# Eight-core macaron layer: the second block's variance, the first groups and the start's loads in another order

## The chip, the cores and the metric

The kernel runs on the 8 cores of one Trainium2 chip. Each core works on two of the 16 sequences by itself; no data passes between cores. The metric is the device time of the slowest core in microseconds (us): 2771.95 us, the median of three runs (2770.78 to 2772.46). The profile is of one more execution that took 2772.54 us, and the times of the trace are counted from the start of its slowest core's span.

## The reference, cut to what matters

```python
x = x + 0.5 * ffn(layernorm(x))
x = x + attention(layernorm(x))          # 8 heads, causal, with an RMS norm of its own
x = x + 0.5 * ffn(layernorm(x))

def ffn(x):                              # x: 2048 x 1024 for each sequence
    lt = x[1:17]                         # 16 early tokens: 8 "even" rows, 8 "odd" rows
    m1, m2 = products of even and odd rows, shaped like W1 and W2
    h = gelu(x @ (W1 + scale * m1).T + b1)        # 4096 wide
    return h @ (W2 + scale * m2).T + b2
```

So the weights of a feed-forward layer depend on the first tokens of the normalized sequence. They must be put together on the chip, slab by slab, after the norm of the first block of 512 tokens.

## The kernel before, in words

Everything is kept transposed: channels on the 128 partitions in 8 chunks (`cc` 0 to 7), tokens along the free axis. `R` holds the residual stream of a whole sequence in f32, `xn` the normalized chunks in bf16, `arena` the gelu outputs or the heads' tensors. A feed-forward stage (`f1` ahead of attention, `f2` behind it) works on two halves of 1024 tokens, each of two blocks of 512.

*Norm of a block.* VectorE (or Pool) adds the 8 chunks (`ln_add`), ScalarE squares them (`ln_square`), TensorE turns sum and squares into mean and mean square in two PSUM banks by multiplying with a matrix of 1/1024 (`ln_mean`, `ln_square`). ScalarE squares the mean (`ln_musq`), VectorE subtracts (`ln_var`), ScalarE takes Ln and Exp (`ln_rstd`), and VectorE makes each chunk by a subtraction and a multiplication (`ln_one`, lines 983 and 989). Nearly all norms are made inside the w2 phase of the half before. A half is called fresh where that cannot be, since its first block has only just come: the first half of the first `f1`, and the first half of both `f2`. There are three fresh halves.

*Weight slabs.* One slab is 512 of the 4096 hidden columns (w1) or 128 of the outputs (w2). SyncE loads its two f32 halves into `F` (line 1346) and a broadcast row of even tokens into `ev` (line 1337); VectorE's `make` writes `wb = ev * odd + F` in four instructions for each half (line 1031), over three buffers. The first two slabs of a fresh half take their even row from a PSUM bank instead, written by TensorE (`even_row`, line 477).

*Groups.* A w1 group (q, nh) is slab q times block nh: four PSUM banks, each of 8 matmuls (line 521), and each bank is emptied by ScalarE's gelu (line 802). `quads` gives the order of the 16 groups; in a fresh half it begins with slabs 0 to 2 on block 0, and then takes the same slabs on block 1. A group's first matmul waits until all 8 chunks of its block are normalized.

What sets the order is the code of each engine's program: an engine works strictly in the order of its list and waits on semaphores. In a fresh half VectorE's list reads slab 1, slab 2, then the variance of block 1 and its chunks. On ScalarE the Ln and Exp of that variance stand ahead of the first gelu.

Of the kernel before, what the change touches and what calls it, by code (L numbers as in the profile page):

```python
# [8 lines left out]
AF = mybir.ActivationFunctionType  # L9
# [8 lines left out]
CC = 8  # L18
# [34 lines left out]
class Sig:  # L53
# [18 lines left out]
    "add", "var", "sub", "xnd", "res", "nmax", "nprod", "nneg", "recip", "hi", "lo", "comb", "take", "oaev", "mask", "tsub", "tok", "lq_ev", "addp", "ope", "resp", "resa", "wbt",  # L72
)
DMA_SIGS = ("ini", "late", "xp0", "xp1", "xp2", "xp3", "evw", "evq", "ev0", "ev1", "xs1", "xs2", "fl0", "fl1", "wc0", "wc1", "wc2", "last") + tuple(
# [201 lines left out]
def emit(tables):  # L276
# [10 lines left out]
    with contextlib.ExitStack() as ctx:  # L287
# [100 lines left out]
        def sq_place(st, n0, cc):  # L388

            if (st == "f2" and n0 < NT) or (st, n0) == ("f1", 512):  # L390
# [3 lines left out]
        def pool_sum(st, n0):  # L394

            return st == "f2" and n0 < NT

        def even_place(n):

            return ps[4] if even_on_pe(n) else ev[n % 2]  # L400
# [32 lines left out]
        def tensor_program(pe):  # L433
# [8 lines left out]
            def ln_mean(st, seq, n0):  # L442
# [3 lines left out]
                if pool_sum(st, n0):  # L446
# [7 lines left out]
            def ln_square(st, seq, n0, cc):  # L454
# [5 lines left out]
                pe.matmul(ps[b][:, :], meanb[:, :], sq_place(st, n0, cc), start=(cc == 0), stop=(cc == CC - 1)).then_inc(g["sq_mm"].sem, g["sq_mm"].up((k, cc)))  # L460
# [11 lines left out]
            def even_row(n):  # L472
# [3 lines left out]
                bank_free(4)  # L476
                pe.matmul(ps[4][:, :], ident[0:16, 0:1].broadcast_to([16, 128]),
                          lt_place(st, seq)[:, j * 512:(j + 1) * 512], start=True, stop=True).then_inc(g["even_mm"].sem, g["even_mm"].up(n))
                freed[4] = ("wbt", (n, 1))
# [27 lines left out]
            def ffn(st, seq):  # L507
                f = (st, seq)
                for ti in range(2):
                    t0 = ti * NT  # L510
                    base = USE_NO[("w1", st, seq, ti, 0)]
                    for n, (q, nh) in enumerate(quads(st, seq, ti)):
                        use = base + q
                        wt = wb[use % 3]
                        pe.wait_ge(g["xnd"].sem, g["xnd"].at((st, seq, t0 + nh * 512, CC - 1)))
                        for i in range(4):
                            bank_free(i)
                            for cc in range(CC):
                                if i == 0 and cc % 4 == 0:
                                    pe.wait_ge(g["wbt"].sem, g["wbt"].at((use, cc // 4)))  # L520
                                m = pe.matmul(ps[i][:, :], wt[:, cc * 512 + i * 128: cc * 512 + (i + 1) * 128],  # L521
                                              xsl(st, cc, t0 + nh * 512), start=(cc == 0), stop=(cc == CC - 1))
                            m.then_inc(g["h_mm"].sem, g["h_mm"].up((f, ti, q, nh, i)))
                            freed[i] = ("gelu", (f, ti, q, nh, i))
                            if i == 0 and n == 0 and even_on_pe(base + 1):
                                even_row(base + 1)
                            if n == 0 and fresh(st, seq, ti) and st == "f1":
                                ln_square(st, seq, 512, 2 * i)
                                ln_square(st, seq, 512, 2 * i + 1)
                        if n == 0 and fresh(st, seq, ti) and st == "f1":  # L530
# [895 lines left out]
```

## Time and profile before

| what | value |
|---|---|
| profiled execution, device time | 2772.54 us |
| its span on the slowest core (core 0) | 2770.8 us |
| spans of the 8 cores | 2764.8 to 2770.8 us |
| TensorE busy | 2658.2 us, 96% |
| VectorE, ScalarE, Pool busy | 1442.5, 1116.4, 221.4 us |
| share of TensorE in the chain that ended last | 92% |
| mean granted clock of TensorE, core by core | 0.984 to 0.990 |

TensorE is the engine to watch: it is busy 96% of the span, so what a change can give is in the few places where it is idle or has its lower clock. The device time is 1.7 us more than the span, for what lies around the program.

### The profile page before, as it was taken

The numbers are of one execution on the slowest core, as the hardware profiler recorded it, in microseconds if no ns is written. First come the engines' busy times: TensorE is split into PE (matmuls) and PEld (weight loads), VectorE is DVE, ScalarE is ACT, GpSimd is POOL, SyncE is SP. The second block draws the span as 40 slices with busy tenths as digits, with TensorE's granted clock in tenths as the row PEclk, the third lists the DMA queues.
The fourth block names the chain that finished last, engine by engine and source line by source line (L and its number), as shares of the span: only waits on it lengthen the run. The fifth ranks groups of instructions, "written<-read, shape, count | busy, mean of one in ns | idle before, by whom it ended". The sixth has DMA issues, their size and how long they took to land.

```text
span 2770.8 us, 40534 instructions; the slowest of 8 cores (2764.8 to 2770.8 us)
## 1 busy us (share of the span) xinstructions
PE 2658.2 (96%) x12662; PEld 1185.9 (43%) x12662; DVE 1442.5 (52%) x2268; ACT 1116.4 (40%) x1829; POOL 221.4 (8%) x376
## 2 busy tenths in 40 slices
PE   3999999999999799999999999999999997999999
PEld 1444444434444344444444444444444443444444
DVE  6457437734344554743754674474434445457433
ACT  2332332356677433233233223323666754322320
POOL 0000000011112500000000000000111133000000
PEclk7999999999999899999999999999999998999999
DMA  7556746312102344884785355442201103647644
GB/s 204 165 155 150 192 131 152 53 16 32 16 1 47 89 139 141 231 234 129 213 232 184 122 177 165 140 116 31 31 2 17 47 2 112 195 144 206 179 145 141
DMA packets 75881, 337.89 MB, mean 122 GB/s; under 512 B 8608, under 2 KB 24352, under 8 KB 42912
## 3 DMA queue, kind: packets, MB, share of 16 engines
q1 hardware_dynamic: 61216, 297.29, 37.3%
q0 software_dynamic: 14208, 37.75, 7.0%
q8 instruction: 114, 1.87, 0.3%
q14 instruction: 87, 0.71, 0.1%
q10 hardware_dynamic: 256, 0.26, 0.0%
HBM read 335.02 MB, written 17.04 MB: 127 GB/s over the span
## 4 chain that ended last, share of the span: by engine, by line
PE 92%; DVE 3%; issue 2%; DMA 1%; ACT 1%; POOL 0%; SPq 0%; DVEq 0%; ACTq 0%; POOLq 0%
PE ps L542 32%; PE ps L521 31%; PE ps L603 8%; PE ps L650 4%; PE ps L662 4%; PE ps L599 4%; PE ps L570 3%; PE ps L460 1%; PE ps L675 1%; PE ps L678 1%; DMA xn<-wall 1%; DVE wb L1031 1%; PE ps L450 1%; ACT pb L901 0%; PE ps L625 0%
## 5 line engine op out<-in xcount | busy, mean ns | idle before, releaser
L521 PE MATMUL ps<-xn,wb 128*128 128x512 bf16 x4096 | 895.7, 382 | 56.5 <-ACT arena L802 44.9
L542 PE MATMUL ps<-arena,wb 128*128 128x512 bf16 x4096 | 899.9, 379 | 0.0
L1031 DVE SCALAR_TENSOR_TENSOR wb<-ev,oddc,xn 128x512 bf16<-128x512 bf16 x976 | 664.2, 746 | 446.9 <-PE ps L521 305.2
L521 PEld LDWEIGHTS ps<-xn,wb 128*128 128x128 bf16 x4096 | 402.3, 98 | 548.1 <-issue 71.7
L542 PEld LDWEIGHTS ps<-arena,wb 128*128 128x128 bf16 x4096 | 400.7, 98 | 488.5 <-issue 9.1
L802 ACT ACTIVATE arena<-ps,small 128x512 bf16<-128x512 f32 x512 | 350.2, 687 | 514.3 <-PE ps L521 514.2
L901 ACT ACTIVATE pb<-ps,negm 128x512 bf16<-128x512 f32 (+3 forms) x640 | 370.3, 620 | 190.3 <-PE ps L650 186.9
L812 ACT ACTIVATE pb<-ps,b2half 128x512 f32<-128x512 f32 x128 | 87.9, 687 | 647.3 <-PE ps L542 647.3
L1089 DVE TENSOR_TENSOR R<-R,pb 128x512 f32<-128x512 f32 x128 | 88.6, 692 | 354.5 <-ACT pb L812 354.3
L603 PE MATMUL ps<-xn,wb 128*128 128x512 bf16 x1024 | 253.7, 383 | 0.9 <-DVE arena L1138 0.6
L650 PE MATMUL ps<-arena 128*128 128x512 bf16 (+3 forms) x640 | 220.8, 348 | 8.3 <-ACT pb L901 4.4
L662 PE MATMUL ps<-pb,arena 128*128 128x512 bf16 (+3 forms) x640 | 219.7, 347 | 8.1 <-POOL pb L1267 6.9
L603 PEld LDWEIGHTS ps<-xn,wb 128*128 128x128 bf16 x1024 | 97.9, 98 | 115.8 <-issue 12.4
L1267 POOL TENSOR_TENSOR pb<-pb,tri 128x128 bf16<-128x128 bf16 x256 | 107.1, 428 | 495.8 <-ACT pb L901 493.7
L1142 DVE CAST arena<-ps 128x512 bf16<-128x512 f32 x80 | 55.2, 690 | 146.6 <-PE ps L603 79.6
L570 PE MATMUL ps<-arena,wb 128*128 128x512 bf16 x512 | 126.9, 384 | 1.4 <-ACT pb L916 1.3
L599 PE MATMUL ps<-wb,xn 128*128 128x512 bf16 x512 | 122.6, 379 | 0.1
L726 ACT ACTIVATE sqt<-R 128x512 bf16<-128x512 f32 x144 | 82.9, 621 | 68.8 <-PE ps L460 66.0
L650 PEld LDWEIGHTS ps<-arena 128*128 128x128 bf16 x640 | 63.1, 99 | 91.9 <-issue 39.8
L1233 POOL DMA_DIRECT2D wb<-wall x16 | 12.5, 783 | 1086.0 <-PE ps L542 955.9
L662 PEld LDWEIGHTS ps<-pb,arena 128*128 128x128 bf16 x640 | 62.6, 98 | 66.2 <-issue 12.9
L1110 DVE TENSOR_TENSOR R<-R,ps 128x512 f32<-128x512 f32 x64 | 43.2, 685 | 78.7 <-PE ps L570 78.7
(97 smaller groups left out, 1388.2 us busy)
## 6 DMA issues: line engine op xcount, KB each, us to landing
xn<-wall SPq DMA_DIRECT2D x256, 1024.0 KB, 6.7
wb<-wall POOLq DMA_DIRECT2D x16, 1024.0 KB, 11.2
ev<-evd SPq DMA_DIRECT2D x122, 128.0 KB, 7.8
outT<-R POOLq DMA_DIRECT2D x24, 512.0 KB, 6.7
R<-xT SPq DMA_DIRECT2D x16, 512.0 KB, 9.7
R<-xT POOLq DMA_DIRECT2D x16, 512.0 KB, 9.1
outT<-R SPq DMA_DIRECT2D x16, 256.0 KB, 7.1
evd<-sqt ACTq DMA_DIRECT2D x5, 32.0 KB, 1.6
```

The lines of the kernel that those rows point to most:

```text
L521: m = pe.matmul(ps[i][:, :], wt[:, cc * 512 + i * 128: cc * 512 + (i + 1) * 128], xsl(st, cc, t0 + nh * 512), start=(cc == 0), stop=(cc == ...
L542: m = pe.matmul(ps[b][:, :], wt[:, k * 128:(k + 1) * 128], h_act(k // 4 + 8 * (k % 4), nh), start=(k == 0), stop=(k == HC - 1))
L570: m = pe.matmul(ps[b][:, :], wo[hh][:, fc * 1024 + oc * 128: fc * 1024 + (oc + 1) * 128], arena[:, o0:o0 + 512], start=(first and f8 == f0 ...
L599: m = pe.matmul(ps[b][:, :], xsl("at", cc, nb * 128, 128), wt[:, cc * 512:(cc + 1) * 512], start=(cc == 0), stop=(cc == CC - 1))
L603: m = pe.matmul(ps[b][:, :], wt[:, c0:c0 + 128], xsl("at", cc, nb * 512), start=(cc == 0), stop=(cc == CC - 1))
L650: pe.matmul(ps[b][:, w0:512], arena[:, k0:k0 + 128], arena[:, q0 + w0:q0 + 512], start=True, stop=True).then_inc(g["s_mm"].sem, g["s_mm"]. ...
L662: pe.matmul(ps[ob][:, w0:512], arena[:, v0:v0 + 128], pb[:, p0 + w0:p0 + 512], start=(kt == 0), stop=(kt == 4 * qb + 3)).then_inc(g["pv_mm ...
L802: act.activation(h_act(hc, nh), ps[i][:, :], AF.Gelu, bias=b1c[:, hc:hc + 1]).then_inc(g["gelu"].sem, g["gelu"].up((f, ti, q, nh, i)))
L901: act.activation(pb[:, p0 + w0:p0 + 512], ps[S_BANK[gi % 3]][:, w0:512], AF.Exp, bias=negm[:, h:h + 1]).then_inc(g["exp"].sem, g["exp"].up ...
L1031: i = dve.scalar_tensor_tensor(wb[n % 3][:, cc * 512:(cc + 1) * 512], even_place(n)[:, :], odd[:, i0 * 8 + cc: i0 * 8 + cc + 1], F[half][: ...
L1089: dve.tensor_add(rsl(oc, n0), rsl(oc, n0), evt[n % 2][:, :]).then_inc(g["res"].sem, g["res"].up((seq, st, oc, n0)))
L1267: pool.tensor_mul(pb[:, c0:c0 + 128], pb[:, c0:c0 + 128], tri[:, :]).then_inc(g["mask"].sem, g["mask"].up((seq, gi)))
```

## The change

All of it concerns the fresh halves, and most of it only the first one (`cold`: `f1`, first sequence, first half).

- **Variance of block 1.** VectorE takes it before slab 1 (in `f2`) or right behind slab 0 (in the first half), and makes block 1's chunks before slab 2.
- **Groups.** A fresh half now begins with slabs 0 and 1 on block 0, then on block 1. The groups of slab 0 go chunk by chunk over the four banks and wait for one chunk at a time; those of slab 1 go in two halves of four chunks.
- **Even rows.** Only slabs 0 and 1 of the very first half still take them from PSUM, now from two banks (5 and 4) written one behind the other. In `f2` all slabs load them from DRAM, and for slab 0 this load stands behind its two `F` loads in SyncE's list.
- **Loads at the start.** The five constant loads go from SyncE's queue to ScalarE's; the second half of slab 0's `F` load goes behind the load of block 1; each piece of block 1 gets a semaphore of its own.
- **ScalarE at the start.** It waits for the constants first, takes a one-element Ln, then squares over four slots instead of two, and copies the mean of both blocks to SBUF for Pool.
- **Pool at the start.** It adds up block 1 (seven additions, on VectorE before), and makes chunks 4, 5 and 6 of both blocks.

```diff
 def quads(st, seq, ti):
     if fresh(st, seq, ti):
-        first = [(0, 0), (1, 0), (2, 0), (0, 1), (1, 1), (2, 1)]
-        return first + [(q, nh) for q in range(3, 8) for nh in range(2)]
+        return [(0, 0), (1, 0), (0, 1), (1, 1)] + [(q, nh) for q in range(2, 8) for nh in range(2)]
+def chunk_steps(st, seq, ti, q):
+    if fresh(st, seq, ti) and q == 0:
+        return [(0, 1), (1, 2), (2, 3), (3, 4), (4, 5), (5, 6), (6, 8)]
+    if fresh(st, seq, ti) and q == 1:
+        return [(0, 4), (4, 8)]
+    return [(0, 8)]
+def cold(st, seq, n0):
+    return st == "f1" and seq == 0 and n0 < NT
+def applied_by_pool(st, seq, n0, cc):
+    return cold(st, seq, n0) and 4 <= cc < 7
 def even_on_pe(n):
-    kind, st, seq, ti, j = USES[n][0]
-    return kind == "w1" and fresh(st, seq, ti) and j < 2
+    return n < 2
...
@@ tensor_program, ffn @@
+                        for c0, c1 in steps:
+                            for i in range(4):
+                                if c0 == 0:
+                                    bank_free(i)
+                                for cc in range(c0, c1):
+                                    if i == 0 and cc % 4 == 0:
+                                        pe.wait_ge(g["wbt"].sem, g["wbt"].at((use, cc // 4)))
+                                    if i == 0 and len(steps) > 1:
+                                        done = g["xnp" if applied_by_pool(st, seq, n0, cc) else "xnd"]
+                                        pe.wait_ge(done.sem, done.at((st, seq, n0, cc)))
...
+                            if cold(st, seq, n0) and n == 0 and 1 <= c0 <= 3:
+                                for cc in ((0, 1), (2, 3), (4, 5, 6, 7))[c0 - 1]:
+                                    ln_square(st, seq, 512, cc)
+                                if c0 == 2:
+                                    ln_mean(st, seq, 512)
...
@@ vector_program, ffn @@
                     if fresh(st, seq, ti):
-                        make_slab(base + 1)
+                        if not cold(st, seq, 512):
+                            ln_var(st, seq, 512)
+                            make_slab(base + 1)
+                        else:
+                            make(base + 1, 0)
+                            ln_one(st, seq, 512, 0)
+                            make(base + 1, 1)
+                        ln_apply(st, seq, 512, 1 if cold(st, seq, 512) else 0)
                         make_slab(base + 2)
-                        ln_var(st, seq, 512)
-                        ln_apply(st, seq, 512)
...
@@ vector_program, start @@
-                for cc in range(CC):
-                    ln_one("f1", 0, 0, cc)
-                    if cc == 3:
-                        make(0, 0)
+                ln_one("f1", 0, 0, 0)
+                ln_one("f1", 0, 0, 1)
+                make(0, 0)
+                ln_one("f1", 0, 0, 2)
+                ln_one("f1", 0, 0, 3)
                 make(0, 1)
-                ln_sum("f1", 0, 512)
+                ln_var("f1", 0, 512)
+                ln_one("f1", 0, 0, 7)
...
@@ gpsimd_program @@
+            def start():
+                for j in range(7):
+                    ln_add("f1", 0, 512, j)
+                ln_apply("f1", 0, 0)
+                ln_apply("f1", 0, 512)
...
@@ scalar_program, front @@
+                for dst, src in ((meanb, consts["mean_bf"]), (cols, consts["cols_f32"]), (meanf, consts["mean_f32"]),
+                                 (ident, consts["ident_bf"]), (small, smallh)):
+                    act.dma_start(dst[:, :], src).then_inc(ini.sem, ini.up("all"))
+                act.wait_ge(ini.sem, ini.at("all"))
+                act.activation(nrx[:, 0:1], cols[:, 0:1], AF.Ln).then_inc(g["warm"].sem, g["warm"].up(0))
...
                 ln_squares(st, seq, 0)
                 ln_musq(st, seq, 0)
+                mean_copy(st, seq, 0)
                 ln_rstd(st, seq, 0)
                 tokens(st, seq)
...
@@ sync_program @@
+                early = name[:2] == ("w1", "f2") and name[3:] == (0, 0)
+                if not even_on_pe(n) and not early:
+                    even_load(k, n)
...
+                    if k == 0 and half == 0:
+                        x_block(1)
+                if early:
+                    even_load(k, n)
```

**VectorE at the very start**, before: from the second half of slab 0 (`wb0`) to the variance of block 1 (`tC<-ps7`).

```order
L1031 SCALAR_TENSOR_TENSOR wb0<-ps4,oddc0,xn 128x512 x3
L956 TENSOR_TENSOR tC<-R 128x512 [waits xs1]
L959 TENSOR_TENSOR tC<-tC,R 128x512 [waits add] x6
L1031 SCALAR_TENSOR_TENSOR wb1<-ps4,oddc0,xn 128x512 [waits even_mm,odd,fl0]
L1031 SCALAR_TENSOR_TENSOR wb1<-ps4,oddc0,xn 128x512 x3
L1031 SCALAR_TENSOR_TENSOR wb1<-ps4,oddc0,xn 128x512 [waits fl1]
L1031 SCALAR_TENSOR_TENSOR wb1<-ps4,oddc0,xn 128x512 x3
L1031 SCALAR_TENSOR_TENSOR wb2<-ev0,oddc0,xn 128x512 [waits ev0,odd,fl0]
L1031 SCALAR_TENSOR_TENSOR wb2<-ev0,oddc0,xn 128x512 x3
L1031 SCALAR_TENSOR_TENSOR wb2<-ev0,oddc0,xn 128x512 [waits fl1]
L1031 SCALAR_TENSOR_TENSOR wb2<-ev0,oddc0,xn 128x512 x3
L971 TENSOR_TENSOR tC<-ps7,tC 128x512 [waits musq,sq_mm]
```

The same place of VectorE's list now, from chunk 3 of block 0 on (`ps6` and `ps5` hold the means of blocks 0 and 1).

```order
L1028 TENSOR_TENSOR xn<-tA,rstd 128x512 [waits sub]
L1071 SCALAR_TENSOR_TENSOR wb0<-ps5,oddc0,xn 128x512 [waits fl1]
L1071 SCALAR_TENSOR_TENSOR wb0<-ps5,oddc0,xn 128x512 x3
L1009 TENSOR_TENSOR tC<-ps7,tC 128x512 [waits musq,sq_mm]
L1022 TENSOR_TENSOR tA<-R,ps6 128x512 [waits xnd]
L1028 TENSOR_TENSOR xn<-tA,rstd 128x512 [waits sub]
L1071 SCALAR_TENSOR_TENSOR wb1<-ps4,oddc0,xn 128x512 [waits even_mm,odd,fl0]
L1071 SCALAR_TENSOR_TENSOR wb1<-ps4,oddc0,xn 128x512 x3
L1022 TENSOR_TENSOR tB<-R,ps5 128x512 [waits rstd,xnd]
L1028 TENSOR_TENSOR xn<-tB,tC 128x512 [waits sub]
L1071 SCALAR_TENSOR_TENSOR wb1<-ps4,oddc0,xn 128x512 [waits fl1]
L1071 SCALAR_TENSOR_TENSOR wb1<-ps4,oddc0,xn 128x512 x3
```

The seven additions (lines 956 and 959) are gone from VectorE, chunks 4 to 6 too, and the variance stands right behind slab 0, ahead of 2 slabs that it followed.

**VectorE at the start of `f2`**, before: from the second half of slab 0 (here `wb1`) to the first chunk of block 1.

```order
L1031 SCALAR_TENSOR_TENSOR wb1<-ps4,oddc1,xn 128x512 [waits fl1]
L1031 SCALAR_TENSOR_TENSOR wb1<-ps4,oddc1,xn 128x512 x3
L1031 SCALAR_TENSOR_TENSOR wb2<-ps4,oddc1,xn 128x512 [waits even_mm,odd,op_mm,fl0]
L1031 SCALAR_TENSOR_TENSOR wb2<-ps4,oddc1,xn 128x512 x3
L1031 SCALAR_TENSOR_TENSOR wb2<-ps4,oddc1,xn 128x512 [waits fl1]
L1031 SCALAR_TENSOR_TENSOR wb2<-ps4,oddc1,xn 128x512 x3
L1031 SCALAR_TENSOR_TENSOR wb0<-ev0,oddc1,xn 128x512 [waits ev0,odd,op_mm,fl0]
L1031 SCALAR_TENSOR_TENSOR wb0<-ev0,oddc1,xn 128x512 x3
L1031 SCALAR_TENSOR_TENSOR wb0<-ev0,oddc1,xn 128x512 [waits fl1]
L1031 SCALAR_TENSOR_TENSOR wb0<-ev0,oddc1,xn 128x512 x3
L971 TENSOR_TENSOR tC<-ps7,tC 128x512 [waits musq,sq_mm]
L983 TENSOR_TENSOR tB<-R,ps5 128x512 [waits rstd,xnd,proj_mm]
```

And now.

```order
L1071 SCALAR_TENSOR_TENSOR wb1<-ev0,oddc1,xn 128x512 [waits fl1]
L1071 SCALAR_TENSOR_TENSOR wb1<-ev0,oddc1,xn 128x512 x3
L1009 TENSOR_TENSOR tC<-ps7,tC 128x512 [waits musq,sq_mm]
L1071 SCALAR_TENSOR_TENSOR wb2<-ev1,oddc1,xn 128x512 [waits ev1,odd,op_mm,fl0]
L1071 SCALAR_TENSOR_TENSOR wb2<-ev1,oddc1,xn 128x512 x3
L1071 SCALAR_TENSOR_TENSOR wb2<-ev1,oddc1,xn 128x512 [waits fl1]
L1071 SCALAR_TENSOR_TENSOR wb2<-ev1,oddc1,xn 128x512 x3
L1022 TENSOR_TENSOR tB<-R,ps5 128x512 [waits rstd,xnd,proj_mm]
L1028 TENSOR_TENSOR xn<-tB,tC 128x512 [waits sub]
L1022 TENSOR_TENSOR tA<-R,ps5 128x512
L1028 TENSOR_TENSOR xn<-tA,tC 128x512 [waits sub]
L1022 TENSOR_TENSOR tB<-R,ps5 128x512 [waits xnd]
```

The variance has passed both slabs, block 1's chunks have passed slab 2, and slab rows are read from `ev` instead of `ps4`.

**TensorE in the very first group**, before: banks `ps0` and `ps1` with the even row (line 477) and squares of block 1 (line 460).

```order
L521 MATMUL ps0<-xn,wb0 128x512 [waits xnd,wbt]
L521 MATMUL ps0<-xn,wb0 128x512 x3
L521 MATMUL ps0<-xn,wb0 128x512 [waits wbt]
L521 MATMUL ps0<-xn,wb0 128x512 x3
L477 MATMUL ps4<-xn,ident 128x512 [waits lt_ev,wbt]
L460 MATMUL ps7<-xn,meanb 128x512 [waits lq_ev,sq]
L460 MATMUL ps7<-xn,meanb 128x512 [waits sq]
L521 MATMUL ps1<-xn,wb0 128x512 x8
```

And now, from the first matmul of the group to the mean of block 1 (line 471), in steps of one chunk.

```order
L549 MATMUL ps0<-xn,wb0 128x512 [waits xnd]
L549 MATMUL ps1<-xn,wb0 128x512
L549 MATMUL ps2<-xn,wb0 128x512
L549 MATMUL ps3<-xn,wb0 128x512
L481 MATMUL ps7<-xn,meanb 128x512 [waits lq_ev,sq]
L481 MATMUL ps7<-xn,meanb 128x512 [waits sq]
L549 MATMUL ps0<-xn,wb0 128x512 [waits xnd]
L549 MATMUL ps1<-xn,wb0 128x512
L549 MATMUL ps2<-xn,wb0 128x512
L549 MATMUL ps3<-xn,wb0 128x512
L481 MATMUL ps7<-xn,meanb 128x512 [waits sq] x2
L471 MATMUL ps5<-tC,meanf 128x512 [waits wbt,addp]
```

A bank now gets one matmul a step. The mean of block 1 goes to bank 5 and so waits until slab 0 is made from that bank (`wbt`), besides Pool's sum (`addp`).

## Rows read from the trace of the kernel before

**Rows 1.** TensorE's waits in the whole span: total us, times, longest us.

```profile
PE ps L521 <- ACT arena L802: 44.9, 3, 15.5
PE ps L460 <- DMA small<-smallh: 13.9, 1, 13.9
PE ps L521 <- DVE xn L989: 10.9, 1, 10.9
...
PE ps L521 <- DVE wb L1031: 0.7, 1, 0.7
```

**Rows 2.** Timeline of the first 70 us: start, duration, engine, line [idle before <- releaser].

```profile
6.09 0.74 SPq L1315 DMA_DIRECT2D small<-smallh  x1
...
10.97 3.08 DVE L959 TENSOR_TENSOR tB<-tB,R 128x512 f32<-128x512 f32 x4 [0.67 <-DMA R<-xT]
...
23.57 0.63 ACT L746 ACTIVATE rstd<-rstd 128x512 f32<-128x512 f32 x1
...
27.48 0.58 PE L477 MATMUL ps<-xn,ident 16*128 16x512 bf16 x1 [1.24 <-ACT xn L761]
27.69 0.68 DVE L983 TENSOR_TENSOR tB<-R,ps 128x512 f32<-128x512 f32 x1
...
28.47 0.69 DVE L989 TENSOR_TENSOR xn<-tB,rstd 128x512 bf16<-128x512 f32 x1
...
30.47 2.72 DVE L1031 SCALAR_TENSOR_TENSOR wb<-ps,oddc,xn 128x512 bf16<-128x512 f32 x4
...
47.03 1.89 PE L521 MATMUL ps<-xn,wb 128*128 128x512 bf16 x8
...
48.76 0.59 PE L460 MATMUL ps<-xn,meanb 128*128 128x512 bf16 x2
...
51.35 1.02 PE L450 MATMUL ps<-tC,meanf 128*128 128x512 f32 x2
...
62.15 0.68 DVE L971 TENSOR_TENSOR tC<-ps,tC 128x512 f32<-128x512 f32 x1
```

**Rows 3.** Timeline from 66 us on, TensorE's w1 phase of the first half.

```profile
66.62 106.58 PE L521 MATMUL ps<-xn,wb 128*128 128x512 bf16 x480 [14.25 <-ACT arena L802]
```

**Rows 4.** Timeline, start of the second sequence's `f2`.

```profile
2280.92 0.31 ACTq L775 DMA_DIRECT2D evd<-sqt  x1
...
2296.79 2.96 SPq L1346 DMA_DIRECT2D xn<-wall  x2
...
2301.16 1.89 PE L521 MATMUL ps<-xn,wb 128*128 128x512 bf16 x8
...
2303.88 0.58 ACT L916 COPY pb<-ps 128x512 f32<-128x512 f32 x1 [0.64 <-POOL R L1277]
...
2307.19 2.73 DVE L1031 SCALAR_TENSOR_TENSOR wb<-ps,oddc,xn 128x512 bf16<-128x512 f32 x4 [0.79 <-DMA xn<-wall]
...
2319.33 0.68 DVE L971 TENSOR_TENSOR tC<-ps,tC 128x512 f32<-128x512 f32 x1
```

**Rows 5.** Timeline of TensorE alone, the w1 phases of both `f2`.

```profile
969.59 105.66 PE L521 MATMUL ps<-xn,wb 128*128 128x512 bf16 x480 [15.47 <-ACT arena L802]
...
2323.80 106.10 PE L521 MATMUL ps<-xn,wb 128*128 128x512 bf16 x480 [15.15 <-ACT arena L802]
```

**Rows 6.** Busy time by stretch (PE, PEld, DVE, ACT, POOL), granted clock, DMA share, GB/s.

```profile
2309.00:2323.80 14.80, 0.00 (x1) 0.03 (x2) 8.90 (x14) 3.57 (x5) 0.00 (x0) 0.58 0.78 257
2323.80:2330.00 6.20, 6.20 (x18) 2.31 (x19) 5.68 (x10) 2.32 (x5) 0.00 (x0) 0.62 0.32 90
```

**Rows 7.** The page's DMA issues: count, KB of each, median us from issue to landing.

```profile
ev<-evd SPq DMA_DIRECT2D x122, 128.0 KB, 7.8
...
evd<-sqt ACTq DMA_DIRECT2D x5, 32.0 KB, 1.6
```

**Rows 8.** Timeline where Pool and VectorE work side by side, first sequence's attention tail.

```profile
921.88 4.37 POOL L1245 TENSOR_TENSOR tC<-tC,R 128x512 f32<-128x512 f32 x3 [5.32 <-DVE R L1110]
...
925.82 0.98 DVE L989 TENSOR_TENSOR xn<-tA,rstd 128x512 bf16<-128x512 f32 x1
```

More of the change, by code:

```diff
@@ L459, in ln_square @@
                 pe.wait_ge(g["sq"].sem, g["sq"].at((k, cc)))
[L460 removed]
+                pe.matmul(ps[b][:, :], meanb[:, :], sq_place(st, seq, n0, cc), start=(cc == 0), stop=(cc == CC - 1)).then_inc(g["sq_mm"].sem, g["sq_mm"].up((k, cc)))
                 freed[b] = ("var", k)
@@ L514, in ffn @@
                         wt = wb[use % 3]
-                        pe.wait_ge(g["xnd"].sem, g["xnd"].at((st, seq, t0 + nh * 512, CC - 1)))
-                        for i in range(4):
-                            bank_free(i)
-                            for cc in range(CC):
[L519 to L529, printed above, removed]
@@ L530, in ffn @@
-                        if n == 0 and fresh(st, seq, ti) and st == "f1":
-                            ln_mean(st, seq, 512)
+                        n0 = t0 + nh * 512
+                        steps = chunk_steps(st, seq, ti, q)
+                        if len(steps) == 1:
+                            pe.wait_ge(g["xnd"].sem, g["xnd"].at((st, seq, n0, CC - 1)))
+                        for c0, c1 in steps:
[8 more added lines that the diff above has]
+                                        pe.wait_ge(done.sem, done.at((st, seq, n0, cc)))
+                                    m = pe.matmul(ps[i][:, :], wt[:, cc * 512 + i * 128: cc * 512 + (i + 1) * 128],
+                                                  xsl(st, cc, n0), start=(cc == 0), stop=(cc == CC - 1))
+                                if c1 == CC:
+                                    m.then_inc(g["h_mm"].sem, g["h_mm"].up((f, ti, q, nh, i)))
+                                    freed[i] = ("gelu", (f, ti, q, nh, i))
+                            if cold(st, seq, n0) and n == 0 and 1 <= c0 <= 3:
[3 more added lines that the diff above has]
+                                    ln_mean(st, seq, 512)
@@ L980, in ln_one @@
                 t = tB if cc % 2 == 0 else tA
-                if cc >= 2:
-                    dve.wait_ge(g["xnd"].sem, g["xnd"].at((st, seq, n0, cc - 2)))
+                mine = [c for c in range(cc) if c % 2 == cc % 2 and not applied_by_pool(st, seq, n0, c)]
+                if mine:
+                    dve.wait_ge(g["xnd"].sem, g["xnd"].at((st, seq, n0, mine[-1])))
                 dve.tensor_sub(t[:, :], rsl(cc, n0), ps[b][:, :]).then_inc(g["sub"].sem, g["sub"].up((k, cc)))
@@ L1008, in first_tokens, with ln_apply @@
                 held["tk"] = [("tok", (st, seq)), ("tr_mm", (st, seq)), ("odd", (st, seq))]
-            def ln_apply(st, seq, n0):
-                for cc in range(CC):
-                    ln_one(st, seq, n0, cc)
+            def ln_apply(st, seq, n0, c0=0):
+                for cc in range(c0, CC):
+                    if not applied_by_pool(st, seq, n0, cc):
+                        ln_one(st, seq, n0, cc)
             def make(n, half):
@@ L1278, in attn @@
                         g["resp"].sem, g["resp"].up((seq, qb, oc)))
+            start()
             for seq in range(BPC):
```

125 lines of the change are left out of this document (72 added, 53 removed).

## The prediction

> **What bounds the kernel now.** I read the waits of TensorE first. It is busy 96% of the span, and of the rest one entry stands out: its w1 matmuls (line 521) waited 44.9 us for ScalarE's gelu in three waits, the longest 15.5 us [rows 1]. The reader is to see in the timeline that these are the three fresh halves: 14.25 us before the second group of the very first half [rows 3], 15.47 and 15.15 us in the two `f2` [rows 5]. Each time the gelu itself is not slow. ScalarE's list has the Ln and Exp of block 1's variance ahead of it, and VectorE takes that variance only behind slabs 1 and 2, which wait for DMA: in the first half at 62.15 [rows 2], in the last `f2` at 2319.33 [rows 4], while TensorE had finished its first group some 10 us before.
>
> The waits cost more than their length. In the idle stretch 2309.00 to 2323.80 the granted clock averages 0.58, and 0.62 in the 6.2 us of full work behind it [rows 6]: TensorE falls to the lower of its two levels (1.2 of 2.4 GHz) and takes some microseconds of work to come back. At full clock 8 matmuls take 48.76 - 47.03 = 1.73 us [rows 2], one 0.216, a group of 32 6.92, and 480 of them 103.8. The three phases of 480 took 106.58, 105.66 and 106.10 [rows 3, 5], so 2.8, 1.9 and 2.3 us went to the clock.
>
> The third loss is the start. TensorE waits 13.9 us for the constants and 10.9 us for all chunks of block 0 [rows 1], and its second group begins only at 66.62.
>
> **The two `f2`.** The variance's inputs are ready near 2300, when the first group begins at 2301.16 [rows 4]. VectorE takes it in 0.68 us ahead of slab 1, which has to wait for its F halves anyway: the second, issued at about 2299.4, ended VectorE's wait only at 2307.19. ScalarE has its last copy for the attention tail until 2303.88 + 0.58 = 2304.46. In the trace TensorE restarts 2323.80 - 2319.33 = 4.47 us after the variance starts, 3.7 after the Ln can start; so a gelu has freed a bank by 2304.5 + 3.7 = 2308.2. The first group ends at 2301.16 + 6.92 = 2308.1. The wait shrinks to about 0.2 us.
>
> What is late next? Group (1, 0) needs slab 1: its second half is made 2307.19 to 2309.9 [rows 4], and the group, now in halves, wants it at 2308.3 + 3.46 = 2311.8. It ends at 2315.3. Block 1's eight chunks, at 0.68 + 0.69, about 1.4 us each [rows 2], run from 2309.9 to 2321.1. Group (0, 1), a chunk at a time, wants its last chunk at 2315.3 + 0.3 + 6.25 x 0.86 = 2321.0. That fits with nothing to spare, and ends at 2322.6. Slab 2 is made from 2321.1 to 2326.6 and wanted behind (1, 1) at 2329.5. Slab 3 waits for group (0, 1), then a load and 2.7 us for each half: by some 2337, wanted at 2343. Where a chunked group ends, its four banks end within 1.3 us, and gelus of 0.6 to 0.7 us cost the next group perhaps 0.3 us. So about 0.6 us remain of 15.15 + 2.3, and the even-row matmul (0.2) goes as well: gain 17.0. The first sequence gives 15.47 + 1.9 + 0.2 - 0.6 = 17.0.
>
> The even rows' loads are new on SyncE's queue, and stand behind the store of the tokens, issued at 2280.92. The store takes 1.6, a row 7.8 us [rows 7]: about 2291, against 2294 at which VectorE wants it (2296.79, where the next load follows the first half made, less 2.72). Behind them in the queue stands slab 1's F load, which can't go before 2296.79 anyway. I cost both at nothing; the cover is 3 us thick.
>
> **The start.** Call R the time at which block 0's 1/deviation is ready, 23.57 + 0.63 = 24.2 before [rows 2]. Two things move it. The constants were landed 7.8 us after the last issue at 6.09 [rows 1, 2]. On ScalarE's queue the last is issued near 4; with 1.6 us to land, as that queue shows when little else moves [rows 7], they are there at 5.6, with 7.8 at 11.8. I take the middle, 8.7. The Ln's table load is 4.47 less four operations of about 0.7, so about 1.7 us (an estimate), and eight squares at about 0.6 then end at 15.2, since four slots don't make them wait. Mean (1.02), the two variance steps, Ln and Exp and their hand-overs come to some 5.5 us. R is 21, at the earliest 19 (block 0's last piece was added by 14.05 [rows 2]) and at the latest 24.2. The mean's copy lies beside the subtraction.
>
> The trace shows for a queue only how long it took when it stood behind block 0, or alone. The Trainium skill's page "DMA: Bandwidth & Descriptors" (Queues, rings and completion order) says that each DMA engine takes turns between queues a packet at a time, by which the constants would not stand behind block 0 and R would lie near its early end, 2 us under my sum. No row of this kernel shows two queues at once at the start.
>
> From R the path is: tokens, transposes and the even row 28.06 - 24.20 = 3.9; half a slab 2.72; chunks 2 and 3, 2.8, plus 0.6 for Pool beside them (0.98 instead of 0.69 for the multiplication [rows 2, 8]); the other half slab 2.72. That is R + 12.7. TensorE's mean of block 1 waits for just this half, since it needs bank 5: mean 1.02, a step 0.86, four squares 0.86; variance 0.7; chunk 7 1.4; half of slab 1 2.7; chunk 0 of block 1 1.7; the other half 2.7: R + 24.7. TensorE then has half of group (1, 0) left, 3.46, and (0, 1) and (1, 1), 13.8. With 1.6 for hand-overs, four groups are done at R + 43.6 = 64.6. Before they were done at 66.62 + 3 x 6.92 + 2.8 = 90.2. Gain 25.6. Pool's seven additions (4.37 / 3 = 1.46 each with VectorE beside [rows 8]) and its first three chunks (some 9 us) end near 36, when TensorE comes to chunk 4 at about 37; its second three follow inside the making of slab 1.
>
> F's halves stay covered: slab 0's second half now comes behind the two megabytes of block 1, which were issued behind it before, so all six megabytes land as early as they did, and it is wanted only at R + 10 = 31. Later slabs have the same spacing as before. The per-chunk order costs nothing in itself: the squares' matmuls (line 460) go to another bank between line 521's and follow at the same pace [rows 2].
>
> **Sum.** 25.6 + 17.0 + 17.0 = 59.6, so 2772.5 - 59.6 = 2712.9 against the profiled execution, whose time lies 0.6 above the median of the runs: 2712.4.
>
> **Rivals.** *The start gives half.* The constants land as late as before (R = 24.2), TensorE stays at 1.2 GHz through its first group (+3), and VectorE's multiplications wait for whole Pool instructions: 4 on the path, 1.46 each instead of the 0.3 charged, +4.6. Four groups at 75.4, gain 14.8, time 2723. For it: the first group runs with gaps. Against it: beside Pool the multiplication grew by 0.29 only [rows 8]. The Trainium skill's "SBUF — State Buffer" (Who interferes with whom) has just this rule against the change: the port pair that VectorE and Pool share is an exclusive lock, held for a whole instruction, while the trace's 0.98 looks like less.
>
> *The start gives more*: R at 19 and full clock, gain 28, and no loss at (0, 1): 2709 or less.
>
> *`f2` waits for chunks.* Without slack, a slab half landing 2 to 3 us later moves every chunk: up to 5 us for both, 2717.5.
>
> *Hidden anyway.* The slabs, not the groups, set the pace, and the time comes back as waits for `wb`. Against it: such waits total 0.7 us in the whole span [rows 1]. Then 2772.
>
> *Slower.* Matmuls that change the bank (28 of the 32 in each of the six groups of slab 0, 168) cost extra, as when a bank's sum must be put away. At 0.36 us each the 60 are eaten; at 0.4 it is 2780. The square rows speak against it.
>
> **How the numbers follow.** Forecast (all three waits go, start 20 to 28): 0.66. Start gives half: 0.14. More: 0.08. Waits for chunks: 0.07. Hidden: 0.03. Slower: 0.02. The range 2705 to 2723 holds the forecast, the two small cases and about half of the first rival, some 0.85 together. A measurement of this kernel can tell 0.2%, 5.5 us, from no change: faster 0.95, same 0.03, slower 0.02.
>
> **What would show it.** Line 521's waits for gelu fall from 44.9 us to under 3; the variance of block 1 stands ahead of slab 1 near 2300 less the gains so far; phases of 480 matmuls in both `f2` take near 104 us; the w2 phase begins near 147.5 instead of 173.2. A new wait of line 521 for `xn` or `wb` of more than 3 us in a fresh half, or a first group past 45 us, would make the prediction wrong.

## The result, and the profile after

The changed kernel takes 2734.4 us (median), 0.9862 [0.9843, 0.9881] of the kernel before: faster by 38 us, not by the 60 that were forecast, and outside the range of 2705 to 2723. Its profiled execution took 2734.6 us, with a span of 2733.1 on core 3. (In some executions the cores of a die ran slower throughout; the ratios leave these out, except that of the kernel with the second row ahead of the group, which holds two, and for the two kernels whose median holds them the profiled span is given instead.)

Cut into stages on the slowest core of each execution, the 37.7 us between the two spans lie so:

| stage | before | after | gain | forecast |
|---|---|---|---|---|
| start to the first w2 matmul | 173.03 | 154.41 | 18.6 | 25.6 |
| from there to the first `f2` w1 matmul | 773.59 | 775.25 | -1.7 | 0 |
| w1 phase of the first `f2` | 128.46 | 118.06 | 10.4 | 17.0 |
| w1 phase of the second `f2` | 128.58 | 118.72 | 9.9 | 17.0 |
| the rest | 1567.14 | 1566.63 | 0.5 | 0 |

So all three terms came short by about 7 us. The first view is TensorE's waits in the whole span, the same view as [rows 1]: total us, times, longest us.

```profile
PE ps L481 <- ACT xn L752: 20.6, 6, 17.5
PE ps L549 <- ACT pb L954: 8.4, 8, 1.3
...
PE ps L549 <- DVE wb L1071: 6.6, 4, 2.9
...
PE ps L549 <- ACT arena L840: 2.0, 4, 1.1
...
PE ps L549 <- DVE xn L1028: 0.4, 1, 0.4
```

The w1 matmuls (line 521 before, 549 now) wait 2.0 us for the gelu instead of 44.9: what the change was made for has happened. Two entries are new: 17.5 us at the start for the first squares (line 752), in the place of the 13.9 for the constants, and eight small ones for `pb L954`, the copies with which ScalarE empties the banks of the attention tail.

The timeline of the second sequence's `f2` start, which answers to [rows 4, 5]; columns are start, duration, engine, line, and the idle time before with its releaser.

```profile
2264.53 13.46 DVE L1071 SCALAR_TENSOR_TENSOR wb<-ev,oddc,xn 128x512 bf16<-128x512 bf16 x8
...
2273.46 0.38 PE L549 MATMUL ps<-xn,wb 128*128 128x512 bf16 x1 [0.86 <-ACT pb L954]
...
2274.92 0.38 PE L549 MATMUL ps<-xn,wb 128*128 128x512 bf16 x1 [1.08 <-ACT pb L954]
...
2276.59 0.59 PE L549 MATMUL ps<-xn,wb 128*128 128x512 bf16 x1 [1.30 <-ACT pb L954]
...
2277.91 0.68 DVE L1009 TENSOR_TENSOR tC<-ps,tC 128x512 f32<-128x512 f32 x1
2278.26 8.58 PE L549 MATMUL ps<-xn,wb 128*128 128x512 bf16 x29 [1.09 <-ACT pb L954]
2278.51 8.82 DVE L1071 SCALAR_TENSOR_TENSOR wb<-ev,oddc,xn 128x512 bf16<-128x512 bf16 x8
...
2285.63 1.28 ACT L840 ACT_TABLE_LOAD   x1 [5.50 <-PE ps L549]
2286.92 2.42 ACT L840 ACTIVATE arena<-ps,small 128x512 bf16<-128x512 f32 x4
...
2287.97 4.26 PE L549 MATMUL ps<-xn,wb 128*128 128x512 bf16 x19 [1.12 <-ACT arena L840]
```

Three things are to be seen. Slab 0 takes 13.46 us for its eight instructions, where a slab takes twice 2.73 [rows 4]. The variance (line 1009) stands behind it, at 2277.91. And the first group, which now begins with one chunk in each of four banks, steps from bank to bank at the pace at which the copies free them, so the four banks end together, near 2287; ScalarE is idle for 5.50 us before the gelu's table load, and the next group begins 14.5 us behind the first, where I had reckoned with 7.

The granted clock tells the rest (same columns as [rows 6]: busy time of PE, PEld, DVE, ACT, POOL, clock, DMA share, GB/s):

```profile
2273.46:2288.00 14.54, 9.95 (x33) 3.67 (x33) 14.47 (x13) 5.47 (x8) 10.67 (x7) 0.77 0.57 176
2288.00:2296.00 8.00, 7.72 (x36) 3.42 (x36) 7.44 (x12) 4.09 (x7) 0.00 (x0) 1.00 0.52 207
```

Over the first group it averages 0.77, between the two levels of 1.2 and 2.4 GHz; from the second group on it is 1.00, where before it was still 0.62 at that point [rows 6].

At the start, the timeline of the same core, which answers to [rows 2, 3]:

```profile
14.97 1.28 ACT L815 ACT_TABLE_LOAD   x1 [14.97 <-DMA small<-smallh]
...
16.71 4.27 ACT L752 ACTIVATE xn<-R 128x512 bf16<-128x512 f32 x8
...
25.76 0.63 ACT L772 ACTIVATE rstd<-rstd 128x512 f32<-128x512 f32 x1
...
34.63 3.57 PE L549 MATMUL ps<-xn,wb 128*128 128x512 bf16 x8 [2.89 <-DVE wb L1071]
...
154.41 5.78 PE L569 MATMUL ps<-arena,wb 128*128 128x512 bf16 x26
```

R, the time of block 0's 1/deviation, is 25.76 + 0.63 = 26.4, not 21. ScalarE does nothing until the constants are there, at 14.97, and then has all eight squares to make. The w2 phase begins 128.0 behind R.

### The profile page after: what moved, and what is told of

It is laid out like the page before. It is cut to its first block, busy times and chain, and to the rows that moved or that the text cites. A ratio compares the mean times of both kernels' runs of the same rounds, so it can differ in the third digit from the quotient of the medians.

```text
span 2733.1 us, 40626 instructions; the slowest of 8 cores (2726.9 to 2733.1 us)
## 1 busy us (share of the span) xinstructions
PE 2653.9 (97%) x12658; PEld 1184.5 (43%) x12658; DVE 1456.7 (53%) x2249; ACT 1117.1 (41%) x1832; POOL 256.7 (9%) x395
## 4 chain that ended last, share of the span: by engine, by line
PE 94%; issue 2%; DVE 2%; ACT 1%; POOL 1%; DMA 0%; ACTq 0%; DVEq 0%; POOLq 0%
PE ps L569 32%; PE ps L549 32%; PE ps L631 8%; PE ps L678 4%; PE ps L690 4%; PE ps L627 4%; PE ps L598 3%; PE ps L481 1%; PE ps L703 1%; PE ps L706 1%; PE ps L471 1%; DVE wb L1071 1%; POOL R L1353 1%; ACT pb L939 0%; DMA small<-smallh 0%
## 5 line engine op out<-in xcount | busy, mean ns | idle before, releaser
L1071 DVE SCALAR_TENSOR_TENSOR wb<-ev,oddc,xn 128x512 bf16<-128x512 bf16 x1008 | 708.2, 769 | 401.6 <-PE ps L549 295.7
## 6 DMA issues: line engine op xcount, KB each, us to landing
ev<-evd SPq DMA_DIRECT2D x126, 128.0 KB, 5.9
```

What stands on the lines that cost most here:

```text
L1071: i = dve.scalar_tensor_tensor(wb[n % 3][:, cc * 512:(cc + 1) * 512], even_place(n)[:, :], odd[:, i0 * 8 + cc: i0 * 8 + cc + 1], F[half][: ...
```

## The experiments

Two questions: what lengthens the first group of both `f2` (the even rows in SBUF, or the order over four banks), and what makes R late (ScalarE's wait for all constants ahead of its squares, theory W, or the second queue, theory Q). Where a kernel's w1 phases are given, they are those of the first and the second `f2` on its slowest core.

### The kernel before, with the even rows of `f2` from SBUF

The move of the even rows alone.

```diff
 def even_on_pe(n):
-    kind, st, seq, ti, j = USES[n][0]
-    return kind == "w1" and fresh(st, seq, ti) and j < 2
+    return n < 2
...
+                early = name[:2] == ("w1", "f2") and name[3:] == (0, 0)
+                if not even_on_pe(n) and not early:
+                    even_load(k, n)
```

> The kernel before, with this one part of the change: in both f2 all even rows are loaded to SBUF, none comes from PSUM. Theory S: slab 0 beside Pool takes about 13.5 us instead of 5.35, block 1's variance comes about 7 us later, each f2 w1 phase grows from 128.5 to about 135, time about 2785. If the source of the row costs nothing, the phases stay at 128.5 and the time at 2772.

Measured: 2785.8 us, 1.0052 [1.0032, 1.0072], and phases of 133.15 and 133.87 instead of 128.46 and 128.58. VectorE's timeline at the second `f2`:

```profile
2300.24 22.80 DVE L1028 SCALAR_TENSOR_TENSOR wb<-ev,oddc,xn 128x512 bf16<-128x512 bf16 x16
```

Two slabs take 22.80 us. By itself the edit that I had put at nothing costs 14 us as a median, 13.0 between the profiled spans; 10 of these are seen in the two phases, and 3.4 in the two stretches ahead of them, in which slab 0 is made.

### The changed kernel, with these even rows from PSUM

```diff
 def even_on_pe(n):
-    return n < 2
+    kind, st, seq, ti, j = USES[n][0]
+    return kind == "w1" and fresh(st, seq, ti) and j < 2
...
+                    if n == 8:                                  # TensorE, in the tail ahead of f2
+                        even_row(USE_NO[("w1", "f2", seq, 0, 0)])
...
+                            if n == 0 and c0 == 0 and st == "f2" and len(steps) > 1 and even_on_pe(base + 1):
+                                even_row(base + 1)              # behind the first group's first step
```

> The changed kernel, but slabs 0 and 1 of both f2 take their even rows from PSUM bank 4 again, as before the change. Theory S (the even row read from SBUF makes the slab's instructions share with Pool's additions: 13.46 us for slab 0 in f2 instead of 5.36, and Pool's 16 additions 26.8 instead of 21.5): slab 0 falls to 5.4 us, Pool's additions to about 22, block 1's variance comes some 8 us sooner after the start of slab 0, and each f2 w1 phase falls from 118.4 to about 114.5; time about 2726. Theory B (the chunk order alone is to blame, since it needs four banks at once and ends them all together): slab 0 may get faster, but the phases stay within 1 us of 118.4, time 2733 to 2735.

Measured: 2732.5 us, 0.9859 [0.9840, 0.9878]; phases 118.42 and 118.73. As a time, nothing has changed. In the trace a lot has. First the slab instructions of the changed kernel, then of this one, near the second `f2` (count, min/median/max ns), and Pool's additions beside them:

```profile
L1071 DVE SCALAR_TENSOR_TENSOR wb<-ev,oddc,xn x19: 739/1747/1754, 2264.5 to 2299.7; 128x512 bf16<-128x512 bf16 x19
...
L1353 POOL TENSOR_TENSOR R<-R,pb x10: 1706/1710/1715, 2262.3 to 2277.4; 128x512 f32<-128x512 f32 x10
```

```profile
L1083 DVE SCALAR_TENSOR_TENSOR wb<-ps,oddc,xn x16: 734/740/749, 2263.5 to 2280.2; 128x512 bf16<-128x512 f32 x16
...
L1366 POOL TENSOR_TENSOR R<-R,pb x11: 1267/1269/1725, 2261.3 to 2274.5; 128x512 f32<-128x512 f32 x11
```

With `ev` in SBUF an instruction takes 1.75 us while Pool works and 0.74 when Pool is done; Pool's own additions take 1.71. With the row in a PSUM bank VectorE needs 0.74 in the same place and Pool 1.27. The Trainium skill's "SBUF — State Buffer" (Who interferes with whom) says that a VectorE instruction with two inputs in SBUF contends with a Pool instruction that reads SBUF, and one with at most one such input, outside VectorE's two-port modes, does not; the traces agree, 1.75 against 0.74. The prediction spoke of a lock held for a whole instruction, and that is more than is seen: in this run the slab's instructions start 0.66 us apart and Pool's additions 1.23, together 1.89, while in the changed kernel one of each takes 1.67.

Pool's pace goes further. ScalarE's copies in the attention tail wait for the buffer that Pool's additions free, first in the changed kernel, then here:

```profile
2274.19 0.59 ACT L954 COPY pb<-ps 128x512 f32<-128x512 f32 x1 [1.09 <-POOL R L1353]
```

```profile
2272.18 0.59 ACT L966 COPY pb<-ps 128x512 f32<-128x512 f32 x1 [0.64 <-POOL R L1366]
```

They follow each other at 1.67 us in the changed kernel and at 1.22 here, so the rows in SBUF also slow the pace at which the first group gets its four banks.

Slab 0 is short again, and yet the time stays. The timeline says why:

```profile
2263.53 5.35 DVE L1083 SCALAR_TENSOR_TENSOR wb<-ps,oddc,xn 128x512 bf16<-128x512 f32 x8
...
2269.76 0.69 DVE L1021 TENSOR_TENSOR tC<-ps,tC 128x512 f32<-128x512 f32 x1 [0.89 <-ACT tC L773]
...
2275.18 8.77 PE L555 MATMUL ps<-xn,wb 128*128 128x512 bf16 x28
2275.56 5.36 DVE L1083 SCALAR_TENSOR_TENSOR wb<-ps,oddc,xn 128x512 bf16<-128x512 f32 x8 [5.11 <-PE ps L503]
...
2283.02 1.28 ACT L852 ACT_TABLE_LOAD   x1 [7.69 <-PE ps L555]
```

The variance is early, but the table load still waits, 7.69 us, for a first bank that ends late; and slab 1 now waits 5.11 us for its even row, which TensorE makes behind a first step that goes at the copies' pace.

### The changed kernel, with the first `f2` group bank by bank

```diff
-def chunk_steps(st, seq, ti, q):
-    if fresh(st, seq, ti) and q == 0:
+def chunk_steps(st, seq, ti, q, nh):
+    if fresh(st, seq, ti) and q == 0 and (nh == 1 or st == "f1"):
```

> The changed kernel, but the first group of both f2 (slab 0 on block 0) goes bank by bank again, eight matmuls each; all else as changed. Theory B: TensorE's waits for the tail's copies at that group (four, 4.1 us) vanish behind the eight matmuls, the first bank is done a quarter into the group so that the gelu's table load no longer lies behind it; each w1 phase falls by about 5 us to 113, time about 2724. Theory S: the copies and the variance are still late because of Pool, so the phases fall by 3 at most, to 115.5, time 2728 to 2734.

Measured: ratio 0.9855 [0.9836, 0.9875], span 2729.8; phases 116.59 and 117.14. Better by 1.5 us a phase, no more:

```profile
2262.87 13.46 DVE L1071 SCALAR_TENSOR_TENSOR wb<-ev,oddc,xn 128x512 bf16<-128x512 bf16 x8
...
2276.47 16.02 PE L549 MATMUL ps<-xn,wb 128*128 128x512 bf16 x62 [3.76 <-DVE wb L1071]
...
2278.48 1.28 ACT L840 ACT_TABLE_LOAD   x1
```

The table load does not wait for TensorE any more. But slab 0 is as long as before, and the first group's first bank, four matmuls in, waits 3.76 us for the slab's second half.

### Both

The two diffs above together.

> Both edits together. If the two theories name the whole of the f2 loss (118.4 - 110.5 = 7.9 us for each), the w1 phases of f2 fall to about 111 and the time to about 2734 - 15 = 2719. If a third cause is left, phases stay above 113.

Measured: 2717.3 us, 0.9806 [0.9789, 0.9823]; phases 112.15 and 111.38, that is 5.9 and 7.3 less than in the changed kernel, where the parts gave at most 1.6.

```profile
2262.79 1.89 PE L555 MATMUL ps<-xn,wb 128*128 128x512 bf16 x8
...
2264.61 0.39 PE L503 MATMUL ps<-xn,ident 16*128 16x512 bf16 x1
...
2265.34 2.73 DVE L1083 SCALAR_TENSOR_TENSOR wb<-ps,oddc,xn 128x512 bf16<-128x512 f32 x4 [2.73 <-DMA xn<-wall]
...
2267.52 1.28 ACT L852 ACT_TABLE_LOAD   x1
...
2278.12 96.21 PE L555 MATMUL ps<-xn,wb 128*128 128x512 bf16 x445 [0.28 <-ACT arena L852]
```

```profile
2262.79:2278.00 15.21, 15.05 (x69) 6.48 (x68) 11.52 (x18) 9.46 (x14) 7.60 (x7) 1.00 0.90 234
```

TensorE is busy 15.05 of the first 15.21 us at a clock of 1.00. Both causes are real: the SBUF rows and the four banks each keep the first gelu late, so taking one away leaves the other in its place. Neither single run would have shown it: with the rows from PSUM the phases stayed, as only theory B expected, and bank by bank they fell by less than 3 us, as only theory S did. This is the 7 us missing in each `f2`.

### Even rows from PSUM, four banks, the second row ahead of the group

Does the order cost by the banks, or only by where it puts the even row?

```diff
+                        if n == 0 and st == "f2" and even_on_pe(base + 1):
+                            even_row(base + 1)                  # ahead of the first group
                         for (c0, c1) in steps:
...
-                            if n == 0 and c0 == 0 and st == "f2" and len(steps) > 1 and even_on_pe(base + 1):
-                                even_row(base + 1)
```

> The even rows of slabs 0 and 1 of both f2 come from PSUM, as in the kernel before, the first group keeps its chunk order over four banks, and TensorE makes slab 1's even row before that group instead of behind its first step. With the row behind the first step (the same kernel otherwise) both f2 w1 phases took 118.4 and 118.7 us, against 111.4 to 112.2 with the first group bank by bank; slab 1 began 5.1 us late there, and the first gelu's table load stood 7.7 us behind TensorE. Theory G (the loss is the four banks that end together, so that the first gelu and the second group come late): slab 1 starts about 5 us earlier, but the table load of the gelu still comes only some 7 us behind ScalarE's last copy; the phases take 116.5 to 118.5. Theory P (the loss is the row's place, the banks cost nothing): the phases take 111.5 to 113.5 and the time is near 2719.

Measured: ratio 0.9888 [0.9836, 0.9939], span 2725.7; phases 116.38 and 116.59.

```profile
2267.89 0.39 PE L503 MATMUL ps<-xn,ident 16*128 16x512 bf16 x1
...
2270.43 5.36 DVE L1083 SCALAR_TENSOR_TENSOR wb<-ps,oddc,xn 128x512 bf16<-128x512 f32 x8 [2.80 <-DMA xn<-wall]
...
2278.41 1.28 ACT L852 ACT_TABLE_LOAD   x1 [5.91 <-PE ps L557]
```

Slab 1 does not wait for its row now, and the phases are 2.0 and 2.1 us shorter; the other 4.2 and 5.2 against bank by bank are the four banks, with 5.91 us of ScalarE idle before the table load. Theory G, as the expectation named it, holds for most, the row's place for the rest.

### The start: squares ahead of the wait for the constants

```diff
+                ln_squares(st, seq, 0)
                 act.wait_ge(ini.sem, ini.at("all"))
-                act.activation(nrx[:, 0:1], cols[:, 0:1], AF.Ln)
...
-                ln_squares(st, seq, 0)
```

> The changed kernel, but ScalarE squares block 0 as its pieces land and waits for the constants only behind the eight squares (the one-element Ln is left out); the constants stay on ScalarE's queue. Theory W (the start is late because the squares now wait for the last constant, landed at 14.9 us, and then take 4.3 us in a row): the last square ends about 1.2 us behind block 0's last piece (15.7), near 17, the 1/deviation of block 0 is ready near 22.3 instead of 26.4, and the first w2 phase begins near 150.3 instead of 154.4. Theory Q alone (what makes the start late is that the constants' small packets on a second queue hold up block 0's pieces): the 1/deviation moves by less than 1.5 us. Time by W about 2730, by Q alone 2733 to 2734.

Measured: 2729.9 us, 0.9851 [0.9838, 0.9864]. As medians over the cores R is 21.5 instead of 24.9, and the w2 phase begins at 148.5 instead of 151.9.

```profile
10.00 2.19 ACT L752 ACTIVATE xn<-R 128x512 bf16<-128x512 f32 x4
...
14.50 3.40 PE L481 MATMUL ps<-xn,meanb 128*128 128x512 bf16 x8 [14.50 <-DMA small<-smallh]
15.18 2.19 ACT L752 ACTIVATE xn<-R 128x512 bf16<-128x512 f32 x4 [2.99 <-PE ps L481]
```

Four squares lie ahead of the constants, and the last four behind TensorE's first matmul: R is 3.4 us earlier, and so is all that follows. Theory W. The other runs bear it out: in the six kernels whose squares wait for the constants the median R is 24.0 to 25.1, in the four with the squares first 21.5 to 22.2.

### The start: the constants back on SyncE's queue

```diff
-                for dst, src in ((meanb, consts["mean_bf"]), ..., (small, smallh)):
-                    act.dma_start(dst[:, :], src)               # ScalarE's queue
...
+            for dst, src in ((meanb, consts["mean_bf"]), ..., (small, smallh)):
+                sp.dma_start(dst[:, :], src)                    # SyncE's queue, behind block 0
```

> The changed kernel, but the constants go back to SyncE's queue behind block 0; ScalarE still waits for them before it squares. Theory Q: block 0's last piece lands near 12.2 again instead of 15.7 and the constants near 13.7 instead of 14.9; by W the squares still wait for the constants, so the 1/deviation comes only 1.2 us sooner, near 25.2, and the time falls by about 1 us to 2733. If the separate queue did help the constants, they land later than 15 here and the time grows.

Measured: 2735.0 us, 0.9868 [0.9854, 0.9883]; R 24.8, w2 phase at 152.0 (medians): the changed kernel's numbers, 24.9 and 151.9. With the squares first as well:

> Both of these: constants on SyncE's queue behind block 0, squares first. W and Q together: last square near 13.4, TensorE's eight squares from 13.7, 1/deviation of block 0 near 20 to 20.5, which is what the prediction had assumed (21), and the first w2 phase begins near 148.5; time about 2728. If R is not what the start hangs on, the w2 phase moves by less than 3 us.

Measured: 2730.8 us, 0.9854 [0.9839, 0.9868]; R 21.5, not the 20 to 20.5 expected, and the w2 phase at 148.8. The queue makes no difference with either order, though the loads do differ (the issues of the first 10 us: count, KB each, median us from issue to landing; first the changed kernel, then the kernel before):

```profile
R<-xT SPq DMA_DIRECT2D x8, 512.0 KB, 14.4
...
small<-smallh ACTq DMA_DIRECT2D x1, 24.5 KB, 10.4
```

```profile
R<-xT SPq DMA_DIRECT2D x7, 512.0 KB, 9.6
...
small<-smallh SPq DMA_DIRECT2D x1, 24.5 KB, 7.6
```

The last constant, issued 1.6 us earlier on a queue of its own (3.1 as a median over the cores), takes 10.4 us instead of 7.6. As medians over the cores the constants land at 13.6 against 13.7 before, and block 0's last piece at 14.5 against 12.5; with the constants back on SyncE's queue it is 13.5 and 12.5. So block 0 does land later, with no price in R. That the second queue is the cause, as theory Q has it, is not shown: without the constants in between, SyncE's queue issues the F load behind block 0 at 3.3 us instead of 7.0, and no run moves the one without the other. The Trainium skill's "DMA: Bandwidth & Descriptors" (Queues, rings and completion order), weighed in the prediction, has the DMA engines take turns between queues; block 0's later landing agrees with it, but the earlier F load could be behind it as well. What I made of it there, constants landing early and R near 19, did not come.

### All repairs together

Even rows from PSUM, first `f2` group bank by bank, constants on SyncE's queue, squares first.

> The start of the last kernel and both f2 edits (even rows of slabs 0 and 1 of f2 from PSUM, first group of f2 bank by bank). If the losses found so far are all of the 22 us that the prediction missed, the f2 phases take 111.4 us each, the first w2 phase begins near 148.5, and the time is 2717.3 less the start's 3 to 5 us: 2712 to 2714, which is the prediction's 2712.4. If the start and f2 were not independent, it stays at 2716 or above.

Measured: 2715.1 us, 0.9796 [0.9781, 0.9811]; phases 111.38 and 111.38; R 22.2, w2 phase at 149.4 (medians), on the slowest core at 150.2. The time lies between the 2712 to 2714 that I expected and the 2716 of the other case. The profiled span is 2712.9: 57.9 us under the kernel before, 22.8 of it at the start, 17.1 and 17.2 in the two `f2`.

### The same, without Pool's chunks

```diff
 def applied_by_pool(st, seq, n0, cc):
-    return cold(st, seq, n0) and 4 <= cc < 7
+    return False
```

> The changed kernel with the three repairs (even rows of f2's slabs 0 and 1 from PSUM, first f2 group bank by bank, constants on SyncE's queue behind block 0 with ScalarE's squares ahead of the wait for them), but VectorE normalises all chunks of the first two blocks, Pool none. With Pool's six chunks the first w2 phase began 127.1 us behind block 0's 1/deviation (R), median over the cores, and the kernel took 2715.1 us. Theory O (sharing the chunks with Pool pays): VectorE's six more chunks at 1.38 us, less up to 3 us in which it idles before block 1's variance and some 1.5 us that Pool's chunks cost VectorE's, bring 1 to 4 us: R + 128 to R + 131, time 2716 to 2719. Rival C (Pool beside VectorE costs as much as it gives): R + 125 to R + 127.5, time 2713 to 2715.5.

Measured: 2713.6 us, 0.9791 [0.9775, 0.9807], with the w2 phase 126.8 us behind R against 127.3 (medians). The timelines of the start, first with Pool's chunks, then without:

```profile
39.52 0.69 DVE L1017 TENSOR_TENSOR tC<-ps,tC 128x512 f32<-128x512 f32 x1 [3.21 <-PE ps L486]
...
49.61 4.26 PE L555 MATMUL ps<-xn,wb 128*128 128x512 bf16 x19 [1.45 <-DVE wb L1079]
```

```profile
39.00 0.68 DVE L1017 TENSOR_TENSOR tC<-ps,tC 128x512 f32<-128x512 f32 x1
...
47.98 4.26 PE L555 MATMUL ps<-xn,wb 128*128 128x512 bf16 x19 [0.36 <-DVE wb L1079]
```

VectorE's three chunks of block 0 fill time in which it waited 3.21 us for TensorE anyway, and without Pool beside it TensorE waits 0.36 us for the slab instead of 1.45. Rival C: sharing the chunks gives nothing that can be measured. The two intervals overlap, so neither kernel is shown to be the faster; both beat the kernel before by about 2%.

## Why the prediction was wrong, point by point

- **The gelu waits go.** Right: 44.9 us became 2.0, and behind the first groups each `f2` runs at full clock, 96.38 us for 445 matmuls, 0.217 each. That mechanism gives what was said once nothing else is in the way: 17.1 and 17.2 us against 17.0.
- **"I cost both at nothing; the cover is 3 us thick."** This step failed. It priced the even rows' loads, which are indeed hidden, but not the instruction that reads them: its operand moved from PSUM to SBUF. Half a slab takes 2.72 and 2.73 us with its row in PSUM [rows 2, 4], and 2.74 with the row in SBUF in the same trace, where Pool is idle: I took the two for equal. [Rows 8] show VectorE and Pool side by side; I used them at the start only. Measured, slab 0 takes 13.46 us instead of 5.35, and Pool's additions and the copies behind them slow down with it.
- **"The per-chunk order costs nothing in itself."** This step failed in both `f2`. Changing the bank is free, as I argued, and that rival (slower) fell: group (0, 1), also chunk by chunk, lies almost whole in the 445 matmuls at 0.217. But a group that begins in four banks needs all four free at once, while the attention tail frees one in 1.5 to 1.7 us (1.0 to 1.2 with the rows in PSUM); and its banks end together, which I had priced at 0.3 us where such a group ends, so the first gelu, and with it the second group, comes late. With the rows in PSUM and ahead of the group, the four banks alone cost 4.2 and 5.2 us. I took "a gelu has freed a bank by 2308.2" from ScalarE's list alone, without asking when TensorE would have finished a bank.
- These two steps, not either alone, cost 6.6 and 7.1 us. Neither was among my rivals, and the alarm that I had named for `f2` did not ring: the longest new wait of these matmuls for a slab is 2.9 us, and the loss sits in waits of 1.3 us and less, a clock of 0.77, and an idle ScalarE.
- **R is 21.** The step that failed is the middle I took for the constants, 8.7: they ended ScalarE's wait at 14.97 on this core, and landed at 13.6 as a median, past even the later of my two figures, 11.8. The rest of that sum held: 1.7 us from there to the squares, 4.3 for them, 5.4 from their end to R. I saw that the squares end later by as much, but not that before, part of them was made while the constants were on their way: the changed order has no such cover, so that R is 26.4 on this core, later than the "latest" of 24.2 that I allowed. It is the latest of the eight; as medians R is 24.9 against 24.0 before, and the w2 phase begins 20.2 us earlier, not 18.6. Here an alarm did ring: the first group's last matmuls ended at 45.96 + 1.67 = 47.6 us on this core, past the 45 that I had named. With the squares first R is 21.5, but for another reason than mine.
- **From R on.** R + 126.6 was forecast for the w2 phase; the median over the cores is 127.2, and 126.8 to 127.8 in every variant of the changed kernel. Right as a total, though the six chunks given to Pool are worth nothing that can be measured; its seven additions were not tested by themselves. In the parts, 0.3 us for a multiplication beside Pool was too little: that of the tokens took 1.35 us on this core (line 1045), 0.29 before.
- **Waits for chunks, hidden anyway, half a start.** The first two fell: the wait for `xn` is 0.4 us, and those for `wb` are 6.6 in all, 0.7 before. The start gave 18.6 of 25.6, more than the 14.8 of "half". That rival's first condition came true, since the constants landed as late as before, and its second in part: the granted clock was 0.50 in the first group's first 3.4 us, and 1.00 from 42 us on.

The sum: 7.0 at the start, 6.6 and 7.1 in the two `f2`, and 1.2 more between, make up the 21.9 us by which the profiled execution missed. Of the 1.2, the stretch from the first w2 phase to `f2` lost 1.7, and the rows in SBUF have a part in it: its median over the cores is 773.4 to 774.9 us in the six kernels that read these rows from SBUF and 771.3 to 773.3 in the six that read them from PSUM, and 1.1 to 1.5 us apart in the three pairs that differ in nothing else. Single cores of one kernel lie up to 2.4 us apart there, so its size on one core is not a firm price.

## What to carry to other kernels

When an operand moves between PSUM and SBUF, price the instruction that reads it again, beside whatever Pool does at that moment. When a group is spread over several banks, ask when all of them come free and when the first one ends, since the next engine starts on the first. Where two faults hold back the same event, undoing either shows nothing: test them together before calling one harmless.

## What the runs showed of the hardware

- `scalar_tensor_tensor` on 128 x 512 with two SBUF inputs beside Pool's additions: 1.75 us instead of 0.74, and Pool 1.71 instead of 1.27. With one input in PSUM neither grows.
- Small loads on a second queue beside large ones on the first, whose next load then is issued 3.7 us earlier: the small ones landed no earlier (13.6 against 13.7 us), block 0's last piece 2.0 us later.
- A first group at stop and go (9.95 us busy in 14.54) had a granted clock of 0.77; first groups kept together (15.05 of 15.21) had 1.00 from the first matmul on.
